# Returning the last four expert tiles' rows by products with 0/1 matrices on TensorE

## The chip, the core and the metric

The kernel runs on one core of a Trainium2 chip. The core has TensorE (PE in the profile; its weight loads are PEld), VectorE (DVE), ScalarE (ACT), GpSimd (POOL) and SyncE (SP), each with an instruction queue of its own that is worked off in order, and 16 DMA engines. Engines wait for each other by semaphores. The metric is the time of one execution on the device, in microseconds.

## The reference

The input is `x` of 8 x 512 tokens with 128 values. What is computed, cut to what matters:

```python
x = layernorm(x + attention(x, W_Q, W_K, W_V))        # causal, one head, per batch of 512
logits = (x @ gate_w + gate_b) / 0.9                  # 8 experts, the best two are kept
probs = softmax(masked logits)
h = gelu(x @ w1[e] + b1[e])                           # 128 -> 512
y = h @ w2[e] + b2[e]                                 # 512 -> 128
out = sum over the token's two experts of probs * y
out = layernorm(out) * ln_g + ln_b
x = layernorm(x + out)
```

## The kernel before

**Stages.** Eight batches of 512 tokens (four token tiles of 128 each, 32 in all, `TB = 4`) go through attention, normalisation and gating in `step(b)`. A token's row of 128 values (with its gate value and its row number in `returned`) is scattered by GpSimd into the region of each of its two experts in the DRAM tensor `slots` (`dispatch`). Then the experts' work goes on in `J = 71` tiles of 128 rows: 8192 rows are 64 tiles, and 7 more are needed because an expert's last tile may be partly filled.

**A tile j.** SyncE loads it from `slots` (`load_slots`). PE transposes it (L480) three tiles ahead (`AHEAD`), DVE's `copy_slots(j)` copies out two one-column values and the transposed tile (L822 to L824) and so lets `expand(j)` start (L548: four fp32 products, each of which the profile shows as two passes). ACT's `gelu(j)` follows, then PE's `contract(j)` four tiles later (`LAG`; L556 the bias, L559 four products of two passes), then DVE's `weigh(j)` (L1048), which multiplies by the gate and writes the result to `y`, a ring of 16 tiles that lies in the tensor `x` (the profile writes `x` for it). GpSimd's `give_back(j)` (L1267) scatters the 128 rows to `returned` in DRAM, at two places k = 0, 1 for a token's two experts. `contract(j)` waits for `h_ready` and for `y_ready` of tile j-4.

**Order of the tiles.** A table worked out on DVE in `first_table` and `rest_table` says which expert and rows each tile has. `PARTS = (4, 6, 7, 8)` are borders in batches: all rows of the first 4 batches are in the first 39 tiles, of the first 6 in 55, of 7 in 63, and of all 8 in 71 (`WHOLE`). With four borders and eight experts the vectors of `rest_table` have 32 elements, and `passed` has 46 x 32 = 1472, on one partition. Its links run on DVE between the tile copies of tiles 8 to 15 (`body(1)`).

**The end.** When all of a batch's rows are back (`wait_whole`), SyncE loads its two contributions (`load_pair`, `pair<-returned`), and DVE adds them (`add_pair`, L1063), takes statistics, and with ACT does two layernorms. For batches 0 to 5 this is cut into units (`FINAL`) that DVE does between the copies and weighings of tiles 46 to 70. Then come the weighings of tiles 67 to 70, and after them `last_steps()` with batches 6 and 7. SyncE's queue at the end is: `wait_whole(2)`, `load_pair(6)`, `wait_whole(3)`, `load_pair(7)`, then the five stores of the output. `contract(67)` to `contract(70)` are PE's last work:

```python
            e = expert_numbers(J, LAG)
            for s in range(LAG):
                contract(J - LAG + s, (J - LAG + s) % UNROLL, e[s]).then_inc(step_done, 1)
```

GpSimd makes the constants at the start; DVE and SyncE wait for all of them (`const_ready`, `NCONST`).

Of the kernel before, what the change touches and what calls it, by code (L numbers as in the profile page):

```python
# [11 lines left out]
ALU = mybir.AluOpType  # L12
# [3 lines left out]
P = 128  # L16
FIRST = 4
UNROLL = 8
LAG = 4
# [10 lines left out]
def moe_block(nc, emb, W_Q, W_K, W_V, gate_w, gate_b, w1, b1, w2, b2, ln_g, ln_b, out):  # L30
    B, S, D = emb.shape
    E, _, F = w1.shape
# [9 lines left out]

    PARTS = (4, 6, 7, 8)
    NP = len(PARTS)
    REGION = N + P
    SLOTS = REGION * E + (E - 1) * P
    J = N * TOPK // P + E - 1
    FULL = FIRST * TB * TOPK - (E - 1)  # L50
    WHOLE = [b * TB * TOPK + E - 1 for b in PARTS]
    REST = J - FULL
    BODIES = -(-J // UNROLL)
    LAST = J - (BODIES - 1) * UNROLL
# [10 lines left out]
    with ctx:  # L65
        def sb(name, shape, dt=F32):
            return ctx.enter_context(nc.sbuf_tensor(name, shape, dt))

        def sem(name):
            return ctx.enter_context(nc.semaphore(name))  # L70
# [87 lines left out]


        EARLY = 4 * TB  # L160
        pair = sb("pair", [P, TOPK, NT, D])
        sum_stats = sb("sum_stats", [P, NT, 6])
        sum_moments = sb("sum_moments", [P, NT, 2])
# [11 lines left out]
        def psT(s):  # L175
            return ps_of_step[(s - AHEAD) % 4][:, 0:P]
# [2 lines left out]
            return ps_of_step[(s + LAG) % 4][:, P:P + D]  # L179

        prefix_psum = A1[:, P:P + (TB + 1) * E]

        const_ready = sem("const_ready")
        ones_ready = sem("ones_ready")
# [21 lines left out]
        pads_known = sem("pads_known")  # L206
        dispatched = [sem(f"dispatched{g}") for g in range(2)]
        padded_out = sem("padded_out")
        emptied = sem("emptied")
        bias_loaded, bias_ready = sem("bias_loaded"), sem("bias_ready")  # L210
        b1_psum, b1_ready = sem("b1_psum"), sem("b1_ready")
        slot_loaded = [sem(f"slot_loaded{s}") for s in range(UNROLL)]
# [10 lines left out]
        late_ready = {b: sem(f"late_ready{b}") for b in (4, 5, 6, 7)}  # L223
        stored = sem("stored")

        NCONST, FIRST_CONST = 13 + B, 4
        UNITS = 3
        UNIT = [(0, 1), (2,), (3,)]
        block = ctx.enter_context(nc.Block())
# [23 lines left out]
        def _(sp):  # L253
# [67 lines left out]
                             w2[e].rearrange("(c p) d -> p c d", p=P)).then_inc(ew_loaded, 16)  # L321
            sp.wait_ge(const_ready, NCONST)
            sp.dma_start(slots[REGION * E:SLOTS, :].rearrange("(j p) w -> p j w", p=P), empty[:, E:BLOCKS, :]).then_inc(emptied, 16)
            for b in range(B - 2):
                copy_rows(b)
            sp.wait_ge(numbers_ready, 1)
# [61 lines left out]
        def _(pe):  # L388
# [162 lines left out]
            def contract(j, s, e):  # L551
                pe.wait_ge(h_ready, j + 1)
                if not isinstance(j, int) or j > 3:
                    pe.wait_ge(y_ready, j - 3)
                o = psY(s)
                nc.tensor.matmul(o, one_hot(e), bias[:], start=True, stop=False)  # L556
                for c in range(FC):
                    w2_c = w2_all[:].bitcast(U8)[:, 4 * c * D:][:, bass.ds(e[0], 4 * D)].bitcast(F32)
                    m = nc.tensor.matmul(o, h[:, s % RING, c * P:(c + 1) * P], w2_c, start=False, stop=(c == FC - 1))  # L559
                return m  # L560

            def expert_numbers(first, n):
                _, e = nc.values_load_multi_w_load_instructions(expert_of[0:1, bass.ds(first, n)],
                                                                engines=[mybir.EngineType.PE], min_val=0, max_val=E - 1,
                                                                skip_runtime_bounds_check_because="table_link() computes 0 .. E - 1")
                return [(pe.snap(k * (4 * FC * D)), pe.snap(k * (2 * P))) for k in e]
# [30 lines left out]
            e = expert_numbers(J, LAG)  # L597
            for s in range(LAG):
                contract(J - LAG + s, (J - LAG + s) % UNROLL, e[s]).then_inc(step_done, 1)

        @block.scalar
        def _(act):
# [172 lines left out]
        def _(dve):  # L775
# [41 lines left out]
            def copy_slots(j, s):  # L817
                if isinstance(j, int) and j < AHEAD:
                    dve.wait_ge(first_psum, j + 1)
                else:  # L820
                    dve.wait_ge(step_done, j - (AHEAD - 1))
                vec.tensor_copy(slot_back[:, bass.ds(j, 1)], slot_x[:, s % UNROLL, BACK:ROW])  # L822
                vec.tensor_copy(slot_gate[:, j % (2 * UNROLL):j % (2 * UNROLL) + 1], slot_x[:, s % UNROLL, GATE:BACK]).then_inc(slot_read, 1)
                vec.tensor_copy(slot_xT[:, s % RING, :], psT(s)).then_inc(slotT_ready, 1)  # L824

            def norm_and_choose(b, norm=True, choose=True, route=None, table=False):

# [66 lines left out]
            def route_link(b, q):  # L894

                tiles, buf = slice(b * TB, (b + 1) * TB), b % 2
                so_far = running[:, buf, :] if b else first_place[:]
                if q == 0:
                    dve.wait_ge(route_psum, b + 1)
                    vec.tensor_tensor(place[:].rearrange("p (t e) -> p t e", e=E),  # L900
                                      prefix_psum[:, 0:TB * E].rearrange("p (t e) -> p t e", e=E),
                                      so_far.rearrange("p (a e) -> p a e", a=1).broadcast_to([P, TB, E]), ALU.add)
                    vec.tensor_tensor(running[:, 1 - buf, :], prefix_psum[:, TB * E:], so_far, ALU.add).then_inc(route_read, 1)
                elif q == 1:
                    if b + 1 in PARTS:
                        k = PARTS.index(b + 1)
                        vec.tensor_copy(totals[:, k * E:(k + 1) * E], running[0:1, 1 - buf, :])
                    vec.tensor_tensor(picked_place[:], place[:].rearrange("p (a m) -> p a m", a=1).broadcast_to([P, TOPK, TB * E]),
                                      chosen[:, buf, :, :, :].rearrange("p k t e -> p k (t e)"), ALU.mult)
                elif q == 2:  # L910
                    vec.tensor_reduce(slot_f[:], picked_place[:].rearrange("p k (t e) -> p (k t) e", e=E), AX.X, ALU.add)
                    dve.wait_ge(egap_ready, b + 1)
                    vec.tensor_scalar(rows[:, 0, tiles, GATE], egap[:, tiles], -0.5, 0.5, ALU.mult, ALU.add)
                else:
                    vec.tensor_copy(slot_of[:, b, :], slot_f[:])
                    vec.tensor_scalar(rows[:, 1, tiles, GATE], egap[:, tiles], 0.5, 0.5, ALU.mult, ALU.add).then_inc(dispatch_ready, 1)  # L916
# [143 lines left out]
            def add_pair(b):  # L1060
                tiles = slice(b * TB, (b + 1) * TB)
                dve.wait_ge(pair_loaded[b], 16 * TOPK)
                vec.tensor_tensor(pair[:, 0, tiles, :], pair[:, 0, tiles, :], pair[:, 1, tiles, :], ALU.add)  # L1063
# [84 lines left out]
            def take_moments(b):  # L1148
                dve.drain()
                take_stats(b)  # L1150
                dve.drain()
                aggregate(b).then_inc(aggregated, 1)

            def last_steps():
                for q in range(finished_by(J), len(FINAL)):
                    final_unit(q)
                add_pair(6)
                take_moments(6)
                finish_root(2)
                centre_times_g(6)  # L1160
                finish_root(3)
                dve.drain()
                times_rstd_plus_x(6)
                take_moments(6)
                add_pair(7)
                take_moments(7)
                finish_root(4)
                centre_times_g(7)
                finish_root(5)
                dve.drain()  # L1170
                times_rstd_plus_x(7)
                take_moments(7)
                finish_root(6)
                dve.drain()
                for t in range(7 * TB + LAST_ACT, 8 * TB):
                    m = vec.tensor_scalar(pair[:, 1, t, :], pair[:, 0, t, :], sum_rstd[:, t:t + 1], sum_shift[:, t:t + 1],
                                          ALU.mult, ALU.add)
                m.then_inc(late_ready[7], 1)
# [41 lines left out]
        def _(pool):  # L1220
# [19 lines left out]
            for b in range(B):  # L1240
                g_.iota(rows[:, :, b * TB:(b + 1) * TB, BACK], [[N, TOPK], [1, TB]], base=b * S, channel_multiplier=TB,
                        allow_small_or_imprecise_dtypes=True).then_inc(const_ready, 1)
            g_.memset(expert_of[:], 0).then_inc(const_ready, 1)
            g_.memset(bias[:], 0.0).then_inc(const_ready, 1)
            g_.memset(empty[:], 0.0).then_inc(made, 1)
            g_.memset(by_expert[:], 0.0).then_inc(made, 1)
# [18 lines left out]
            def give_back(j):  # L1265
                pool.wait_ge(y_ready, j + 1)
                g_.indirect_dma_start(returned, bass.IndirectOffsetOnAxis(ap=slot_back[:, j:j + 1], axis=0),  # L1267
                                      y[:, j % Y_RING, :], None).then_inc(y_returned[j % Y_RING], 16)

            for b in range(B):  # L1270
                if b == B - 1:
                    for j in range(RETURNS_AHEAD):
                        give_back(j)
                pool.wait_ge(dispatch_ready, b + 1)
                pool.wait_ge(rows_copied[b], 16)
                for t in range(TB):
                    dispatch(b, t)
            for j in range(RETURNS_AHEAD, J):
                give_back(j)


# [24 lines left out]
```

## Time and profile before

| what | us |
|---|---|
| median of 3 runs | 269.65 |
| lowest and highest run | 269.62, 270.47 |
| span of the profiled execution | 269.3 |
| PE busy in it | 233.3 (87%) |
| DVE busy | 171.8 (64%) |
| ACT busy | 179.3 (67%) |
| POOL busy | 142.7 (53%) |

Of the profiled execution only the span, from its first to its last instruction, is recorded; the runs' times hold in addition what lies around it. A busy share is an average over stages with different limits: PE has 87% although it does nothing in the last 20 us. The page cuts the span into 40 slices of 6.7 us; each digit is the busy share in tenths.

### The profile page before, as it was taken

Reading aid. Unit: us, or ns where it says so; the run is one execution under the profiler, and the core shown is the slowest. Engines: PE = TensorE matmul, PEld = TensorE weight load, DVE = VectorE, ACT = ScalarE, POOL = GpSimd, SP = SyncE. Lnnn points to the kernel's source line nnn. Section 1 sums busy time; section 2 is a strip of 40 time slices with the busy share of each in tenths; the row PEclk is TensorE's granted clock in tenths of the full one; section 3 lists DMA queues with packets and bytes.
Section 4 is the critical chain, followed back from the end, with each engine's and each line's share of the span. In section 5 each row is a group of like instructions: output and inputs, shape, how many; then the busy total and the mean of one; then the engine's idle time right before and its main releaser. Section 6 shows DMA issues by size and latency. Waiting matters only on the chain.

```text
span 269.3 us, 7291 instructions
## 1 busy us (share of the span) xinstructions
PE 233.3 (87%) x1867; PEld 213.1 (79%) x1868; DVE 171.8 (64%) x952; ACT 179.3 (67%) x524; POOL 142.7 (53%) x165
## 2 busy tenths in 40 slices
PE   2798998999999877899999999999999999998000
PEld 2547786788788757899999999999999999998000
DVE  0044668688888886458832333355568999899854
ACT  2255766678676578788787565655655996689931
POOL 8300006547776777777877775456444545446400
PEclk9999999999999797999999999999999999999655
DMA  4999012123121553315567776758689676913193
GB/s 117 276 337 319 12 40 68 53 60 102 49 90 62 129 136 114 101 61 121 127 162 213 210 225 178 220 161 232 197 268 348 206 232 156 304 57 119 39 300 90
DMA packets 44800, 42.36 MB, mean 157 GB/s; under 512 B 5440, under 2 KB 33520, under 8 KB 44768
## 3 DMA queue, kind: packets, MB, share of 16 engines
q1 hardware_dynamic: 40448, 33.10, 44.0%
q0 software_dynamic: 4320, 8.92, 9.5%
q8 instruction: 10, 0.16, 0.3%
q14 instruction: 22, 0.18, 0.2%
HBM read 27.89 MB, written 12.01 MB: 148 GB/s over the span
## 4 chain that ended last, share of the span: by engine, by line
PE 51%; DVE 15%; DMA 9%; ACT 8%; issue 5%; SPq 4%; DVEq 3%; ACTq 1%; POOL 1%; POOLq 0%
PE bank L559 14%; PE bank L548 13%; PE bank L413 6%; DMA pair<-returned 5%; PE bank L440 4%; DMA returned<-x,slot_back 3%; PE bank L399 3%; ACT rows L623 2%; DVEq L1128 2%; PE bank L461 2%; PE bank L404 2%; DVE sum_stats L1067 2%; ACT probs L631 2%; PE bank L428 2%; SPq L296 2%
## 5 line engine op out<-in xcount | busy, mean ns | idle before, releaser
L694 ACT ACTIVATE h<-bank,b_cols 128x128 f32<-128x128 f32 x284 | 80.7, 372 | 39.1 <-PE bank L548 38.1
L1267 POOL DMA_INDIRECT returned<-x,slot_back x71 | 70.8, 998 | 52.3 <-DVE x L1048 45.0
L1262 POOL DMA_INDIRECT slots<-rows,slot_of x64 | 63.7, 996 | 57.3 <-DVE rows L916 39.0
L559 PE MATMUL bank<-w_all,h 128*128 x568 | 78.6, 282 | 0.0
L548 PE MATMUL bank<-slot_xT,w_now 128*128 128x128 f32 x568 | 76.4, 278 | 0.0
L548 PEld LDWEIGHTS bank<-slot_xT,w_now 128*128 128x128 f32 x568 | 70.5, 195 | 0.0
L559 PEld LDWEIGHTS bank<-w_all,h 128*128 128x128 f32 x568 | 69.0, 192 | 0.8
L822 DVE CAST slot_back<-slot_x 128x1 uint32<-128x1 f32 x71 | 10.4, 147 | 43.1 <-PE bank L548 43.0
L781 DVE TENSOR_REDUCE negmax<-bank 128x1 f32<-128x128 f32 (+3 forms) x32 | 14.7, 484 | 20.4 <-PE bank L414 20.0
L440 PEld LDWEIGHTS bank<-v,probsT 128*128 128x128 f32 x160 | 20.6, 200 | 5.7 <-issue 3.8
L1048 DVE TENSOR_SCALAR x<-bank,slot_gate 128x128 f32<-128x128 f32 x71 | 23.9, 340 | 0.0
L413 PE MATMUL bank<-xT,gT 128*128 128x128 f32 (+3 forms) x64 | 23.5, 491 | 0.0
L440 PE MATMUL bank<-v,probsT 128*128 128x128 f32 x160 | 22.2, 288 | 0.3 <-ACT probsT L618 0.3
L824 DVE COPY slot_xT<-bank 128x128 f32<-128x128 f32 x71 | 19.8, 279 | 0.1
L480 PE MATMUL bank<-ident,slot_x 128*128 128x128 f32 x71 | 19.5, 279 | 0.4 <-issue 0.4
L631 ACT ACTIVATE probs<-bank,negmax 128x128 f32<-128x128 f32 (+3 forms) x32 | 16.3, 515 | 4.2 <-DVE negmax L781 4.2
L623 ACT ACTIVATE rows<-z,shift,rstd 128x128 f32<-128x128 f32 x32 | 13.2, 484 | 5.9 <-DVE shift L889 5.9
L686 ACT ACTIVATE w_now<-w_all 128x512 f32 x24 | 15.4, 647 | 2.1 <-issue 2.0
L699 ACT ACTIVATE pair<-pair,sum_shift,sum_rstd 128x128 f32<-128x128 f32 x38 | 16.1, 495 | 0.9 <-DVE sum_shift L1056 0.9
L556 PE MATMUL bank<-bias,by_expert 128*128 128x128 f16 x71 | 15.6, 219 | 0.0
L618 ACT ACTIVATE probsT<-bank 128x384 f32<-128x384 f32 (+1 forms) x24 | 11.7, 527 | 5.4 <-PE bank L428 5.4
L1067 DVE BATCH_NORM_STATS2 sum_stats<-pair 128x6 f32<-128x128 f32 x64 | 14.0, 280 | 1.4
(151 smaller groups left out, 301.6 us busy)
## 6 DMA issues: line engine op xcount, KB each, us to landing
w_now<-in_L_ffn_w_dram SPq DMA_DIRECT2D x47, 256.0 KB, 3.3
slot_x<-slots SPq DMA_DIRECT2D x71, 65.0 KB, 2.7
w_all<-in_L_ffn_w_dram SPq DMA_DIRECT2D x16, 256.0 KB, 5.8
pair<-returned SPq DMA_DIRECT2D x16, 256.0 KB, 3.1
x<-n_L_attn_embeddings_dram SPq DMA_DIRECT2D x8, 256.0 KB, 4.1
rows<-rows SPq DMA_DIRECT2D x8, 256.0 KB, 2.8
returned<-x,slot_back POOLq DMA_INDIRECT x71, 3.6
slots<-rows,slot_of POOLq DMA_INDIRECT x64, 2.3
```

Source lines behind the costliest of these rows:

```text
L413: nc.tensor.matmul(score[i], gT[:, i * P:(i + 1) * P], xT[:, 0:(i + 1) * P], start=True, stop=False)
L440: m = nc.tensor.matmul(O[:, i * P:(i + 1) * P], probsT[:, o:o + P], v[:, j, :], start=(j == 0), stop=(j == i))
L480: return nc.tensor.transpose(psT(s), slot_x[:, s, 0:D], ident[:])
L548: m = nc.tensor.matmul(o, w1_now[:, s, cols], slot_xT[:, s % RING, :], start=True, stop=True)
L559: m = nc.tensor.matmul(o, h[:, s % RING, c * P:(c + 1) * P], w2_c, start=False, stop=(c == FC - 1))
L631: m = nc.scalar.activation(probs[:, OFF[i]:OFF[i + 1]], score[i], ACT.Exp, bias=negmax[:, col], accum_out=rowsum[:, col])
L694: m = nc.scalar.activation(h[:, s % RING, cols], bank_[:, cols], ACT.Gelu, bias=b1_cols[:, c:][:, bass.ds(first, 1)])
L824: vec.tensor_copy(slot_xT[:, s % RING, :], psT(s)).then_inc(slotT_ready, 1)
L1048: vec.tensor_scalar(y[:, j % Y_RING, :], psY(s), slot_gate[:, j % (2 * UNROLL):j % (2 * UNROLL) + 1], None, ALU.mult).then_inc(y_ready, 1)
L1067: vec.bn_stats(sum_stats[:, t, :], pair[:, 0, t, :])
L1262: g_.indirect_dma_start(slots, bass.IndirectOffsetOnAxis(ap=slot_of[:, b, c:c + 1], axis=0), rows[:, k, b * TB + t, :], None).then_inc(dis ...
L1267: g_.indirect_dma_start(returned, bass.IndirectOffsetOnAxis(ap=slot_back[:, j:j + 1], axis=0), y[:, j % Y_RING, :], None).then_inc(y_retur ...
```

## The change

Only rows of the last batch's second half (token tiles 30 and 31) can be in the last four tiles, once there is a border behind token tile 29. `PARTS` is now in half batches, (8, 12, 14, 15, 16), so `WHOLE` is (39, 55, 63, 67, 71), and `ENDING = 67`. The tables grow with the number of borders: 40 elements instead of 32, `passed` 46 x 40 = 1840.

- Tiles 67 to 70 aren't scattered any more. `wait_whole(3)`, ahead of `load_pair(7)`, now waits for the returns of tiles 0 to 66.
- For each of them DVE makes a 0/1 matrix `perm` of 128 x 256 in `copy_slots`: does this row belong to that token of the last 256? For it there is a constant `home` (an iota on GpSimd) and a column `far`.
- PE multiplies `perm` with the tile of `y`, two products of 128x128 for a tile, and adds all four tiles up in two places of PSUM (`gather`).
- SyncE writes zeros into the rows of `returned` of token tiles 30 and 31 at the start (`blanked`), since some of them are now written by no scatter. GpSimd waits for that before it dispatches the last batch.
- DVE adds the two sums from PSUM to the last two token tiles behind `add_pair(7)`.

```diff
-    PARTS = (4, 6, 7, 8)
+    HALF = TB // 2
+    PARTS = (4 * 2, 6 * 2, 7 * 2, 7 * 2 + 1, 8 * 2)
-    WHOLE = [b * TB * TOPK + E - 1 for b in PARTS]
+    WHOLE = [b * HALF * TOPK + E - 1 for b in PARTS]
+    ENDING = WHOLE[-2]
...
+        home_psum = (A1[:, 0:D], S01[:, 0:D])
...
             sp.dma_start(slots[REGION * E:SLOTS, :].rearrange("(j p) w -> p j w", p=P), empty[:, E:BLOCKS, :]).then_inc(emptied, 16)
+            for k in range(TOPK):
+                last_rows = returned[k * N + (B - 1) * S:k * N + B * S, :].rearrange("(p t) d -> p t d", p=P)
+                sp.dma_start(last_rows[:, HALF:TB, :], empty[:, 0:HALF, 0:D]).then_inc(blanked, 16)
...
+            def gather(k):
+
+                pe.wait_ge(y_ready, ENDING + k + 1)
+                for t in range(HALF):
+                    m = nc.tensor.matmul(home_psum[t], perm[:, k, t * P:(t + 1) * P], y[:, (ENDING + k) % Y_RING, :],
+                                         start=(k == 0), stop=(k == LAG - 1))
+                if k == LAG - 1:
+                    m.then_inc(gathered, 1)
...
                 contract(J - LAG + s, (J - LAG + s) % UNROLL, e[s]).then_inc(step_done, 1)
+                if s:
+                    gather(s - 1)
+            gather(LAG - 1)
...
+                ending = isinstance(j, int) and j >= ENDING
+                if ending:
+                    at = slot_x[:, s % UNROLL, BACK:ROW]
+                    vec.tensor_scalar(far[:, j - ENDING:j - ENDING + 1], at, float(N), -float(N), ALU.is_ge, ALU.mult)
                 vec.tensor_copy(slot_xT[:, s % RING, :], psT(s)).then_inc(slotT_ready, 1)
+                if ending:
+                    dve.drain()
+                    vec.tensor_scalar(perm[:, j - ENDING, :], home[:], far[:, j - ENDING:j - ENDING + 1], at,
+                                      ALU.subtract, ALU.is_equal)
...
                 add_pair(7)
+                dve.drain()
+                dve.wait_ge(gathered, 1)
+                for t in range(HALF):
+                    late = pair[:, 0, 7 * TB + HALF + t, :]
+                    vec.tensor_tensor(late, late, home_psum[t], ALU.add)
                 take_moments(7)
...
+            g_.iota(home[:], [[1, HALF], [TB, P]], base=N - S + HALF, **small).then_inc(const_ready, 1)
...
+                    pool.wait_ge(blanked, 16 * TOPK)
...
-            for j in range(RETURNS_AHEAD, J):
+            for j in range(RETURNS_AHEAD, ENDING):
                 give_back(j)
```

In the rows of the order, a line of `kernel.py` is followed by the operation, what is written and what is read; `bank` is PSUM. This is DVE before, from the add of batch 5 (a final unit) over the copies and weighings of two tiles, 67 and 68 being copied:

```order
L1063 TENSOR_TENSOR pair<-pair 128x512
L822 CAST slot_back<-slot_x 128x1
L823 COPY slot_gate<-slot_x 128x1
L824 COPY slot_xT<-bank 128x128
L1048 TENSOR_SCALAR x<-bank,slot_gate 128x128
L1067 BN_STATS sum_stats<-pair 128x6 x4
L1071 BN_AGGR sum_moments<-sum_stats 128x2 x4
```

And the same piece of DVE's queue after:

```order
L1097 TENSOR_TENSOR pair<-pair 128x512
L845 CAST slot_back<-slot_x 128x1
L846 COPY slot_gate<-slot_x 128x1
L850 TENSOR_SCALAR far<-slot_x 128x1
L851 COPY slot_xT<-bank 128x128
L854 TENSOR_SCALAR perm<-home,far,slot_x 128x256
L1082 TENSOR_SCALAR x<-bank,slot_gate 128x128
L1101 BN_STATS sum_stats<-pair 128x6 x4
L1105 BN_AGGR sum_moments<-sum_stats 128x2 x4
```

Two instructions (L850, L854) stand in the copy of tile 67, and in the same way in those of 68, 69 and 70; the weighing (L1082) stands behind them.

PE before, its last three contractions from the last product of `contract(67)` on (L556 the bias, L559 the products, ISA and REGISTER_ALU the registers for them):

```order
L559 MATMUL bank<-w_all,h 128x128
L556 ISA
L556 MATMUL bank<-bias,by_expert 128x128
L559 ISA
L559 MATMUL bank<-w_all,h 128x128
L559 REGISTER_ALU
L559 MATMUL bank<-w_all,h 128x128
L559 REGISTER_ALU
L559 MATMUL bank<-w_all,h 128x128
L559 REGISTER_ALU
L559 MATMUL bank<-w_all,h 128x128
L556 ISA
```

PE after, from the last product of `contract(68)` over `gather(0)` (L577) to the start of `contract(70)`:

```order
L568 MATMUL bank<-w_all,h 128x128
L577 MATMUL bank<-x,perm 128x128 x2
L565 ISA
L565 MATMUL bank<-bias,by_expert 128x128
L568 ISA
L568 MATMUL bank<-w_all,h 128x128
...
L568 MATMUL bank<-w_all,h 128x128
L577 MATMUL bank<-x,perm 128x128 x2
L565 ISA
```

Before, a contraction followed the other; now `gather(0)` stands ahead of `contract(69)`, `gather(1)` ahead of `contract(70)`, and the last two gathers at the end.

## Rows read from the trace of the kernel before

**Rows 1.** The page's 40 slices, busy tenths of PE and DVE.
```profile
PE   2798998999999877899999999999999999998000
DVE  0044668688888886458832333355568999899854
```

**Rows 2.** Chain that ended last, in order of time: start us, us, what.
```profile
248.22 0.35 DVE x L1048
...
248.58 0.96 POOL returned L1267
...
252.37 2.24 DMA returned<-x,slot_back
...
255.34 3.14 DMA pair<-returned
```

**Rows 3.** Timeline of DVE, 239 to 269 us: start, us, engine, line, operation.
```profile
239.23 0.34 DVE L1048 TENSOR_SCALAR x<-bank,slot_gate 128x128 f32<-128x128 f32 x1
239.66 1.14 DVE L1094 SCALAR_TENSOR_TENSOR pair<-pair,sum_moments,lng 128x128 f32<-128x128 f32 x4
...
241.36 0.15 DVE L822 CAST slot_back<-slot_x 128x1 uint32<-128x1 f32 x1
...
241.48 0.28 DVE L824 COPY slot_xT<-bank 128x128 f32<-128x128 f32 x1
...
243.17 0.35 DVE L1048 TENSOR_SCALAR x<-bank,slot_gate 128x128 f32<-128x128 f32 x1
...
247.99 1.09 DVE L1048 TENSOR_SCALAR x<-bank,slot_gate 128x128 f32<-128x128 f32 x4
249.00 0.68 DVE L1063 TENSOR_TENSOR pair<-pair 128x512 f32<-128x512 f32 x1
...
255.30 0.38 DVE L1071 BATCH_NORM_AGGREGATE sum_moments<-sum_stats 128x2 f32<-128x6 f32 x4
258.50 0.69 DVE L1063 TENSOR_TENSOR pair<-pair 128x512 f32<-128x512 f32 x1 [2.82 <-DMA pair<-returned]
...
265.78 0.60 DVE L1176 TENSOR_SCALAR pair<-pair,sum_rstd,sum_shift 128x128 f32<-128x128 f32 x2
```

**Rows 4.** Instructions of the tile passed: line, count, ns min/median/max, when, form.
```profile
L948 DVE TENSOR_TENSOR passed<-passed,skip x1: 355/355/355, 82.6 to 82.6; 1x200 f32<-1x200 f32 x1
...
L986 DVE TENSOR_TENSOR passed<-passed,skip x1: 1678/1678/1678, 127.7 to 127.7; 1x1472 f32<-1x1472 f32 x1
```

**Rows 5.** Timeline of DVE, around 133 us, two tile copies.
```profile
131.64 0.13 DVE L822 CAST slot_back<-slot_x 128x1 uint32<-128x1 f32 x1
...
134.24 0.15 DVE L822 CAST slot_back<-slot_x 128x1 uint32<-128x1 f32 x1 [0.67 <-PE bank L548]
```

**Rows 6.** Timeline, first 18 us: GpSimd's last constant, DVE's first use of all.
```profile
8.12 1.09 POOL L1254 TENSOR_SCALAR_AFFINE_SELECT by_expert<-by_expert 128x1024 f16<-128x1024 f16 x1
...
17.63 0.22 DVE L1017 TENSOR_SCALAR bias_f<-bias_f 8x128 f32<-8x128 f32 x1
```

**Rows 7.** Timeline of PE, around 102 us and from 243 us to its end.
```profile
102.12 1.91 PE L548 MATMUL bank<-slot_xT,w_now 128*128 128x128 f32 x8
...
243.09 1.06 PE L548 MATMUL bank<-slot_xT,w_now 128*128 128x128 f32 x8
243.98 0.22 PE L556 MATMUL bank<-bias,by_expert 128*128 128x128 f16 x1
...
244.99 0.22 PE L556 MATMUL bank<-bias,by_expert 128*128 128x128 f16 x1
...
247.20 1.15 PE L559 MATMUL bank<-w_all,h 128*128 x8
```

**Rows 8.** Windows of 1 us: us, PE busy (count), granted clock, DMA share, GB/s.
```profile
101.00:102.00 1.00, 0.29 (x6) 0.73 0.46 93
...
248.00:249.00 1.00, 0.35 (x4) 1.00 0.19 66
...
251.00:252.00 1.00, 0.00 (x0) 0.83 0.20 66
```

More of the change, by code:

```diff
@@ L160, in moe_block @@
         EARLY = 4 * TB
+        home = sb("home", [P, HALF * P])
+        far = sb("far", [P, J - ENDING])
+        perm = sb("perm", [P, J - ENDING, HALF * P])
         pair = sb("pair", [P, TOPK, NT, D])
@@ L208, in moe_block @@
         padded_out = sem("padded_out")
-        emptied = sem("emptied")
+        emptied, blanked, gathered = sem("emptied"), sem("blanked"), sem("gathered")
         bias_loaded, bias_ready = sem("bias_loaded"), sem("bias_ready")
@@ L224, in moe_block @@
         stored = sem("stored")
-        NCONST, FIRST_CONST = 13 + B, 4
+        NCONST, FIRST_CONST = 14 + B, 4
         UNITS = 3
@@ L560, in contract @@
                 return m
+            assert J - ENDING == LAG
+            def gather(k):
[5 more added lines that the diff above has]
+                    m.then_inc(gathered, 1)
             def expert_numbers(first, n):
@@ L904, in route_link @@
                 elif q == 1:
-                    if b + 1 in PARTS:
-                        k = PARTS.index(b + 1)
+                    if 2 * b + 1 in PARTS:
+                        k = PARTS.index(2 * b + 1)
+                        vec.tensor_copy(totals[:, k * E:(k + 1) * E], place[0:1, HALF * E:(HALF + 1) * E])
+                    if 2 * b + 2 in PARTS:
+                        k = PARTS.index(2 * b + 2)
                         vec.tensor_copy(totals[:, k * E:(k + 1) * E], running[0:1, 1 - buf, :])
```

## The prediction

> **What bounds the kernel now.** I read the 40 slices first [rows 1]: TensorE (PE) is at 9 tenths or more from about 110 us to 248 us and then has nothing; VectorE (DVE) fills up from 190 us on and carries the last 20 us. So there are two stretches. In the first, what another engine does is free as long as PE gets no gap; in the second, DVE's own chain and a DMA round trip set the time. The chain that ended last shows the round trip [rows 2]: DVE weighs the last tiles (248.22), GpSimd (POOL) issues the last four scatters one after another from 248.58, the last lands 2.24 us after 252.37, SyncE loads the last batch's rows (255.34, 3.14 us), and DVE adds them at 258.50. The timeline of DVE [rows 3] shows what this costs: 2.82 us of idle time ahead of the add at 258.50. For the rest of the end, from 239 to 255.7 us, its rows follow each other with hardly a wait. That is the thing to hold on to: a round trip of 10 us is hidden but for 2.82 us, and it is hidden behind DVE's work, so DVE work that is put ahead of it is not hidden.
>
> **The middle and the front.** The fifth border makes the vectors of rest_table 40 wide instead of 32, and its large operations 1840 columns instead of 1472. From 355 ns at 200 columns to 1678 ns at 1472 [rows 4] a column is 1.04 ns, so each of the three large ones grows by 0.38 us, and some small ones a little: 1.3 us of DVE in tiles 8 to 15. The tile copies are late there already: the one at 134.24 has waited for PE, two steps of 2.0 us before it would be 130.2, and that copy stands at 131.64, 1.4 us late [rows 5], while PE stays at 9 in that slice [rows 1]. A copy may come from the end of expand(j-3) to the start of expand(j), three steps less 0.9 us, so 5.1 us, for 0.6 us of work; 2.7 us late still fits. Cost nothing; without that cover up to 1.3 us. The iota of `home` (256 columns) stands in POOL's queue ahead of memsets and selects that end at 9.2 us, and DVE goes past its wait for the constants at 17.63 [rows 6]: an 8 us cover for well under 1 us. The two DMAs that blank rows of `returned` stand in SyncE's queue between the blanking of `slots` and its wait for the first normalised rows, and POOL's wait for them comes just before the last batch is dispatched, tens of us later. Both nothing; without cover, two issues of SyncE.
>
> **DVE at the end, ahead of the last weighings.** The order of the changed kernel puts `far`, a drain and `perm` into each of the four copies of tiles 67 to 70, the last of which is the one at 241.36 [rows 3]. Per tile: `far` is one column, and the one-column copies there start 0.06 us apart (241.36 to 241.48 is two). The drain makes `perm` wait for the end of the 128-column copy and a restart: the copy lasts 0.28, and over a drain the next instruction starts 0.09 after the end (239.23 + 0.34 to 239.66), so 0.37 where the weighing now starts 0.20 behind the copy: 0.17 more. `perm` is a TENSOR_SCALAR of 128x256 with two scalars from SBUF; the nearest row is L1176, 128x128 with two such scalars, two in 0.60 us, of which the mean is 0.34, so they start 0.26 apart. With 128 more columns at 1.04 ns it holds DVE for 0.39. Sum 0.62 a tile, **2.5 us** for four; at the least, if the second 128 columns were free, 2.0, and at most 2.6. No wait on that stretch swallows it, so the block of the last four weighings moves from 247.99 to about 250.5.
>
> L1176 reads SBUF and is as long as the weighing L1048, which reads PSUM (0.34, [rows 3]), so I see no double rate in it. The Trainium skill (VectorE: DVE Perf Modes, The perf-mode tier table) has fp32 `tensor_scalar` from SBUF at twice the rate; by that the further 128 columns would cost half, and the four tiles some 2.2 us, as an estimate.
>
> PE feels part of this. The transposed rows of tile 70 come at 243.7 instead of 241.8, so expand(70) starts 0.6 us late (before: 243.09, [rows 7]); contract(67) follows at 244.7; contract(68) needs the weighing of tile 64, which moves from 243.17 to 245.7 [rows 3], and runs from 246.1 to 247.1. ScalarE's gelus follow a root that waits for DVE and move by some 2 us too, the last to about 249 (before, contract(70), which needs it, ran from 247.1). None of this reaches the end by itself.
>
> **The new wait in PE's queue.** I expect this to decide. PE's order is now contract(67), contract(68), gather(0), contract(69), gather(1), contract(70), gather(2), gather(3). gather(0) waits until tile 67 is weighed, and DVE comes to that only after its final units, at 250.5. Before, all four contractions were done at 248.35 while DVE was still busy, and DVE took the four results in one go, 1.01 us from 247.99 to the add at 249.00 [rows 3, 7]. Now contract(69) and contract(70) stand behind gather(0), PE idle from 247.1, though they need nothing of it; and DVE's weighings of 69 and 70, ahead of all of last_steps, wait for them. Chain from 250.5: weighing of 67 0.35; signal and start of PE 0.12 (POOL starts 0.01 after the weighing in [rows 2]; 0.1 allowed for the weights, an estimate); gather(0), 2 products of two passes each, 4 x 0.112 = 0.45 (eight passes of L548 take 0.89, 243.09 to 243.98); contract(69) 1.0 (243.98 to 244.99); gather(1) 0.45; contract(70) to its result 1.15; weighing of 70 and the step to the add 0.3. Together 3.8 us, where the block took 1.0: **2.8 us** more at full clock. Bounds: 2.3 (gathers at half that price) and 3.3 (a further 0.25 us of restart at each gather). The add of batch 6 moves from 249.00 to 254.3, by 5.3 us.
>
> **The clock.** PE would sit idle from 247.1 to 251, 3.9 us. The table of windows [rows 8] shows what happens: the last matmul ended at 248.35, and the granted clock fell within 251 to 252 (0.83), 3.3 us later; at 101 to 102, with PE busy for 0.29 of the us, it fell too. So I expect the low level, half of the full one (1.2 of 2.4 GHz), before or during the chain. Eight passes of L548 at the low level span 1.91 us (102.12) against 1.06 at the high one [rows 7], 0.1 us more a pass; the 24 passes of gather(0), contract(69), gather(1) and contract(70) cost 2.5 us more if all run low, and nothing if the clock falls after them. The fall may come in their midst, and in the slices the clock is back soon after each dip. I take **1.6 us**, between the ends.
>
> **What goes, and what is added behind.** Tiles 67 to 70 no longer go through POOL and DRAM. The load of batch 7 now follows tile 66: weighed by 249.2, scattered 2.24 later, then 0.7 and 3.14 as in [rows 2], landed by 255.5. DVE reaches its add at 255.7 + 5.3 = 261.0 or later: the load is hidden with 5 us to spare, and the **2.8 us** of idle time are gone. The last gather is done by about 257 at the low clock, hidden too. Behind the add come a drain (0.1) and two 128x128 additions from PSUM (0.2 apart, 0.3 for the last, like a copy from PSUM): **0.6 us**. The rest to the end is the same work.
>
> **Sum.** + 2.5 + 2.8 + 1.6 - 2.8 + 0.6 = + 4.7 us. The profiled execution has a span of 269.3 us; the median of the runs is 269.65, 0.35 more for what lies around it, which stays. 269.65 + 4.7 = 274.4 us. With the low ends (2.0, 2.3, 0, 0.5) it is 271.7, with the high ones (2.6, 3.3, 2.5, 0.7) 276.0.
>
> **Rivals.**
> 1. The clock holds, all else as above: 269.65 + 3.1 = 272.8. For it: 3.9 us of idle is hardly more than the 3.3 that the clock held before. Chance 0.20.
> 2. Faster. DVE reaches the weighing of 67 before PE has ended contract(68), so gather(0) waits for nothing; PE then does the same list with three gathers more (+ 0.9), the add of batch 6 moves by 0.6, and the 2.82 us are gained for that and the two additions: 269.65 - 2.8 + 0.6 + 0.6 = 268.0. It decides itself at 247.1: DVE's final units would have to be over by then and not at 250.5. Against it: before the change they end at 247.99, with four finished tiles waiting. Chance 0.05.
> 3. The new DVE work falls into gaps and the clock holds: 269.65 + 2.8 - 2.8 + 0.6 = 270.3. Against it: there are no such gaps. Chance 0.06.
> 4. The middle isn't covered: the longer table delays a copy past its expand and PE loses up to 1.3 us more: 275.7. Against it: 2.7 us late where 4.5 fit. Chance 0.05.
> 5. The load of batch 7 still comes last, though tile 66 is its last row. It would have to land 5 us later than worked out; 269.7. Chance 0.02.
> The forecast, with a low clock for part of the chain, has 0.62.
>
> **Numbers.** 274.4 us; the range takes in rival 1 and the ends of the terms: 271.7 to 276.0. About 0.3% (0.8 us) is what a measurement of this kernel tells from no change: faster 0.05 (rival 2), within it 0.08 (3, 5), slower 0.87 (the rest).
>
> **What would show it.** In the profile after: four TENSOR_SCALAR on perm of 128x256, 0.41 to 0.48 us each; the weighing of tile 67 at about 250.5; PE idle some 4 us ahead of the first product with perm, released by DVE; the last weighings spread over 3 us or more and waiting for PE; no wait of DVE for pair<-returned ahead of the last add; the clock at 0.5 somewhere in 249 to 256. It would be wrong if the four weighings still followed each other at 0.25 us, if DVE still waited for the load of batch 7, or if PE showed gaps between 110 and 235 us.

## The result, and the profile after

| | before | changed |
|---|---|---|
| median of the runs beside each other, us | 270.42 | 274.37 |
| span of the profiled execution, us | 269.3 | 272.9 |
| ratio, 95% interval | | 1.0133 (1.0098 to 1.0168) |

The changed kernel is slower by 1.0 to 1.7%, 2.6 to 4.5 us. The ratio leaves out executions in which the device was disturbed, so it lies below that of the medians, and since two of the profiles below (the border alone, PE kept busy) are of such executions, only distances within their last 40 us are used. A second set of runs of the changed kernel gave 1.0121 (1.0043 to 1.0200). In all its runs the time is 1.8 us more than the span, so the 0.35 us that the prediction put around the span compared two different executions; it added to the median, so the sum doesn't hang on it.

The end, in DVE's timeline of the changed kernel, the rows that answer to [rows 3]; columns are start, duration, engine, line, operation, count, and in brackets the idle time before it and who ended it:

```profile
234.24 0.15 DVE L845 CAST slot_back<-slot_x 128x1 uint32<-128x1 f32 x1
...
234.36 0.14 DVE L850 TENSOR_SCALAR far<-slot_x 128x1 f32<-128x1 f32 x1
234.42 0.28 DVE L851 COPY slot_xT<-bank 128x128 f32<-128x128 f32 x1
234.80 0.41 DVE L854 TENSOR_SCALAR perm<-home,far,slot_x 128x256 f32<-128x256 f32 x1
235.13 0.34 DVE L1082 TENSOR_SCALAR x<-bank,slot_gate 128x128 f32<-128x128 f32 x1
...
249.39 0.58 DVE L1082 TENSOR_SCALAR x<-bank,slot_gate 128x128 f32<-128x128 f32 x2
252.77 0.35 DVE L1082 TENSOR_SCALAR x<-bank,slot_gate 128x128 f32<-128x128 f32 x1 [2.80 <-PE bank L568]
254.60 0.35 DVE L1082 TENSOR_SCALAR x<-bank,slot_gate 128x128 f32<-128x128 f32 x1 [1.48 <-PE bank L568]
254.87 0.68 DVE L1097 TENSOR_TENSOR pair<-pair 128x512 f32<-128x512 f32 x1
...
261.22 0.66 DVE L1097 TENSOR_TENSOR pair<-pair 128x512 f32<-128x512 f32 x1
261.95 0.49 DVE L1204 TENSOR_TENSOR pair<-pair,bank 128x128 f32<-128x128 f32 x2
262.51 0.87 DVE L1101 BATCH_NORM_STATS2 sum_stats<-pair 128x6 f32<-128x128 f32 x4
...
269.35 0.60 DVE L1215 TENSOR_SCALAR pair<-pair,sum_rstd,sum_shift 128x128 f32<-128x128 f32 x2
```

The idle time of 2.82 us ahead of the last L1063 add in [rows 3] is gone: its successor at 261.22 waits for nothing. But the four weighings that stood in one row there are two, then one after 2.80 us of waiting for PE, then one after 1.48 us more.

PE's timeline shows whom DVE waits for, and for whom PE waited first (L577 is `gather`, L565 and L568 a contraction):

```profile
245.15 0.23 PE L565 MATMUL bank<-bias,by_expert 128*128 128x128 f16 x1
245.26 1.15 PE L568 MATMUL bank<-w_all,h 128*128 x8
249.76 1.04 PE L577 MATMUL bank<-x,perm 128*128 128x128 f32 x4 [3.35 <-DVE x L1082]
250.60 0.31 PE L565 MATMUL bank<-bias,by_expert 128*128 128x128 f16 x1
250.71 2.02 PE L568 MATMUL bank<-w_all,h 128*128 x8
252.52 1.04 PE L577 MATMUL bank<-x,perm 128*128 128x128 f32 x4
253.37 0.24 PE L565 MATMUL bank<-bias,by_expert 128*128 128x128 f16 x1
253.45 1.11 PE L568 MATMUL bank<-w_all,h 128*128 x8
254.40 1.32 PE L577 MATMUL bank<-x,perm 128*128 128x128 f32 x8
```

`contract(68)` ends at 246.41; PE stands 3.35 us in front of `gather(0)`; then `contract(69)` takes 1.92 us to the next group instead of 1.0, and only `contract(70)` runs at the usual rate. The windows of 1 us (PE busy, count, granted clock, DMA share, GB/s) say why:

```profile
248.00:249.00 1.00, 0.00 (x0) 1.00 0.19 66
249.00:250.00 1.00, 0.24 (x2) 0.99 0.16 57
250.00:251.00 1.00, 1.00 (x6) 0.50 0.03 8
...
252.00:253.00 1.00, 1.00 (x7) 0.50 0.80 303
253.00:254.00 1.00, 1.00 (x9) 0.80 0.45 172
254.00:255.00 1.00, 1.00 (x10) 1.00 0.73 209
```

The clock was still at its upper level for nearly all of 249 to 250, fell to the lower one (0.50) just after the first gather had begun at 249.76, and was back for most of `contract(70)`.

From these the 3.6 us between the spans can be laid out, stretch by stretch between the same instructions of both kernels:

| stretch | before | changed | difference |
|---|---|---|---|
| start to the copy of tile 67 | 235.13 | 234.24 | - 0.9 |
| copy of tile 67 to the block of the last weighings | 12.86 | 15.15 | + 2.3 |
| block to the add of batch 6 | 1.01 | 5.48 | + 4.5 |
| add of batch 6 to the add of batch 7 | 9.50 | 6.35 | - 3.15 |
| add of batch 7 to its statistics | 0.76 | 1.29 | + 0.5 |
| statistics to L1176, now L1215 | 6.52 | 6.84 | + 0.3 |
| to the end of the span | 3.5 | 3.55 | 0 |

(In the kernel before, the copy of tile 67 is the L822 that starts at 235.13, right after the add of batch 5.) The - 0.9 is not the change's: how long the front takes differs between executions; in the profiles here the copy of tile 67 starts anywhere from 232.7 to 237.6, and in the second profile of the changed kernel itself at 232.71 instead of 234.24. The 0.3 us behind the statistics are mostly a gap of 0.41 us ahead of a DVE instruction that the profile gives to no releaser.

### The profile page after: what moved, and what is told of

It reads as the page before. It is cut to its first block, busy times and chain, and to the rows that moved or that the text cites. A ratio compares the mean times of both kernels' runs of the same rounds, so it can differ in the third digit from the quotient of the medians.

```text
span 272.9 us, 7338 instructions
## 1 busy us (share of the span) xinstructions
PE 236.4 (87%) x1883; PEld 216.1 (79%) x1884; DVE 175.6 (64%) x963; ACT 179.7 (66%) x524; POOL 140.0 (51%) x162
## 4 chain that ended last, share of the span: by engine, by line
PE 52%; DVE 18%; ACT 8%; DMA 7%; DVEq 5%; issue 5%; SPq 4%; ACTq 1%
PE bank L568 15%; PE bank L557 13%; PE bank L422 6%; PE bank L449 4%; DMA pair<-returned 3%; PE bank L408 3%; DVEq L1162 3%; DVE sum_stats L1101 3%; DMA returned<-x,slot_back 3%; ACT rows L646 2%; PE bank L470 2%; PE bank L413 2%; DVE pair L1128 2%; DVE pair L1133 2%; ACT probs L654 2%
## 5 line engine op out<-in xcount | busy, mean ns | idle before, releaser
L1307 POOL DMA_INDIRECT returned<-x,slot_back x67 | 67.1, 1002 | 51.9 <-DVE x L1082 45.8
L1302 POOL DMA_INDIRECT slots<-rows,slot_of x64 | 64.5, 1008 | 56.3 <-DVE rows L950 38.0
L568 PE MATMUL bank<-w_all,h 128*128 x568 | 79.8, 284 | 0.0
L557 PE MATMUL bank<-slot_xT,w_now 128*128 128x128 f32 x568 | 77.2, 280 | 0.1
L568 PEld LDWEIGHTS bank<-w_all,h 128*128 128x128 f32 x568 | 69.9, 194 | 1.0
L1082 DVE TENSOR_SCALAR x<-bank,slot_gate 128x128 f32<-128x128 f32 x71 | 24.1, 341 | 4.3 <-PE bank L568 4.3
L449 PEld LDWEIGHTS bank<-v,probsT 128*128 128x128 f32 x160 | 19.6, 192 | 5.7 <-issue 3.8
L422 PE MATMUL bank<-xT,gT 128*128 128x128 f32 (+3 forms) x64 | 22.6, 476 | 0.0
L449 PE MATMUL bank<-v,probsT 128*128 128x128 f32 x160 | 21.1, 279 | 0.3 <-ACT probsT L641 0.3
L565 PE MATMUL bank<-bias,by_expert 128*128 128x128 f16 x71 | 15.7, 221 | 0.1
```

Source lines behind the costliest of these rows:

```text
L422: nc.tensor.matmul(score[i], gT[:, i * P:(i + 1) * P], xT[:, 0:(i + 1) * P], start=True, stop=False)
L449: m = nc.tensor.matmul(O[:, i * P:(i + 1) * P], probsT[:, o:o + P], v[:, j, :], start=(j == 0), stop=(j == i))
L557: m = nc.tensor.matmul(o, w1_now[:, s, cols], slot_xT[:, s % RING, :], start=True, stop=True)
L1082: vec.tensor_scalar(y[:, j % Y_RING, :], psY(s), slot_gate[:, j % (2 * UNROLL):j % (2 * UNROLL) + 1], None, ALU.mult).then_inc(y_ready, 1)
L1302: g_.indirect_dma_start(slots, bass.IndirectOffsetOnAxis(ap=slot_of[:, b, c:c + 1], axis=0), rows[:, k, b * TB + t, :], None).then_inc(dis ...
```

## The experiments

Each kernel is compared with the kernel before on the same chip. The third column of the table at the end is the time from the start of the block of the last weighings to the add of batch 6 in its profile.

### Gathers behind the last contraction

```diff
-                if s:
-                    gather(s - 1)
-            gather(LAG - 1)
+            for k in range(LAG):
+                gather(k)
```

> The changed kernel with all four gathers behind contract(70), nothing else moved. Queue theory (contract(69) and contract(70) were late only because gather(0) stood ahead of them and waited for DVE): the four weighings follow each other again at 0.25 us, 1.0 us from the first to the add of batch 6 where the changed kernel took 5.5, so the span falls by about 4.4 us, to some 268.5 by the changed kernel's profile, and the kernel comes to within 1 us of the kernel before. DVE theory (the work on perm and the additions are the loss): less than 1 us is gained. The clock falls, but behind the contractions.

Ratio 1.0026 (0.9993 to 1.0059), span 268.5. DVE's timeline:

```profile
249.44 1.09 DVE L1081 TENSOR_SCALAR x<-bank,slot_gate 128x128 f32<-128x128 f32 x4
250.45 0.68 DVE L1096 TENSOR_TENSOR pair<-pair 128x512 f32<-128x512 f32 x1
...
256.80 0.66 DVE L1096 TENSOR_TENSOR pair<-pair 128x512 f32<-128x512 f32 x1
257.53 0.48 DVE L1203 TENSOR_TENSOR pair<-pair,bank 128x128 f32<-128x128 f32 x2
```

The block starts where it did in the changed kernel (249.44, there 249.39) and the add of batch 6 comes 1.01 us later instead of 5.48: 4.5 us less, as the queue theory had it, and the same sums are made by the same products. So the larger loss was the order of PE's queue. All four gathers take 2.05 us behind the contractions and end long before DVE needs them at 257.5:

```profile
249.81 2.05 PE L577 MATMUL bank<-x,perm 128*128 128x128 f32 x16 [0.20 <-DVE x L1081]
```

Over all runs the difference is smaller than in the two profiles: the ratios 1.0133 and 1.0026 are 1.1% or 2.9 us apart. The profiled execution of the changed kernel is 0.6 us above the mean of the runs that its ratio counts, and that with the gathers last 0.8 us below the mean of its own, so some 1.4 of the 4.4 us between the spans belong to these two executions. The 4.5 us of the block stand in the profiles; how long the block was in the executions without a profile isn't known.

### The border alone, and the border with perm

> The kernel before with the fifth border, the constant home and the two blanking DMAs only: all 71 tiles are scattered, no perm, no gather. Both theories: the three large operations of the table take 2.06 instead of 1.68 us, PE shows no gap for them, and the time is that of the kernel before within 0.5 us. If the middle is not covered it is 1 us or more above.

Ratio 1.0008 (0.9983 to 1.0034). In the changed kernel's own profile the three large operations take 2.06 us (1840 columns; 1.68 for 1472 in [rows 4]), and the windows between 110 and 140 us show PE without a gap:

```profile
110.00:120.00 10.00, 10.00 (x96) 9.93 (x95) 5.63 (x41) 7.27 (x24) 7.56 (x9) 1.00 0.20 62
120.00:130.00 10.00, 10.00 (x92) 9.94 (x91) 8.78 (x32) 8.33 (x27) 8.47 (x6) 1.00 0.58 127
130.00:140.00 10.00, 10.00 (x92) 9.94 (x91) 6.12 (x29) 8.40 (x27) 7.56 (x9) 1.00 0.48 128
```

(Each row is the stretch, its length, busy us and count of PE, PEld, DVE, ACT and POOL, the clock, DMA share, GB/s.) Border, constant and blanking cost nothing that can be measured.

To this the next kernel adds `far`, drain and `perm` in the four copies, used by nobody:

> The same as the one with the border only, with far and perm made on DVE for tiles 67 to 70 (the result is used by nobody). The perm work should cost 4 x 0.57 us on DVE ahead of the last weighings, which moves the last scatters and so the load of batch 7: 2.3 us above the border alone. DVE theory would have the larger part of the loss here (3 us or more); if the work fell into gaps it would be 0.

Ratio 1.0096 (1.0062 to 1.0131), against 1.0008: 0.9% or 2.4 us for the work on `perm`. In its profile the block of the last weighings starts at 249.41, 15.17 us behind the copy of tile 67 (234.24) where the kernel before took 12.86, and the wait for the load of batch 7 is as large as ever, because it moved with the weighings:

```profile
249.41 1.09 DVE L1079 TENSOR_SCALAR x<-bank,slot_gate 128x128 f32<-128x128 f32 x4
...
259.93 0.69 DVE L1094 TENSOR_TENSOR pair<-pair 128x512 f32<-128x512 f32 x1 [3.09 <-DMA pair<-returned]
```

### PE kept busy in the gap

```diff
+                if s == 1:
+                    for _ in range(15):
+                        nc.tensor.matmul(A1[:, 3 * P:4 * P], ident[:], ident[:], start=True, stop=True)
                 if s:
                     gather(s - 1)
```

> The changed kernel with 15 idle products (30 passes, 3.4 us) on PE between contract(68) and gather(0), so that PE is not idle there. Clock theory: the clock stays at 1.0 through the gathers, contract(69) takes 1.0 instead of 1.9 us and the chain from the weighing of 67 to the add falls from 5.5 to 3.8 us: 1.6 us below the changed kernel. If the length of the chain had another cause than the clock: no change.

Ratio 1.0081 (1.0047 to 1.0116), against 1.0133 and 1.0121 of the changed kernel; the intervals overlap, so the ratios alone don't settle it. The stretch does, in one profile of this kernel against two of the changed one. (The end of this profile lies 3.4 us later because its front took longer; only the distance counts. From the copy of tile 67 to the block it takes 15.16 us and from add to add 6.35, as the changed kernel does, 15.15 and 6.35.)

```profile
249.65 3.51 PE L622 MATMUL bank<-ident 128*128 128x128 f32 x30
...
252.79 0.58 DVE L1085 TENSOR_SCALAR x<-bank,slot_gate 128x128 f32<-128x128 f32 x2
254.92 0.35 DVE L1085 TENSOR_SCALAR x<-bank,slot_gate 128x128 f32<-128x128 f32 x1 [1.55 <-PE bank L568]
256.37 0.35 DVE L1085 TENSOR_SCALAR x<-bank,slot_gate 128x128 f32<-128x128 f32 x1 [1.10 <-PE bank L568]
256.63 0.68 DVE L1100 TENSOR_TENSOR pair<-pair 128x512 f32<-128x512 f32 x1
```

256.63 - 252.79 = 3.84 us, with the granted clock at 1.00 in each us from 249 to 257, where the changed kernel took 5.48. So of the 4.47 us that the block lost, 2.83 are the order of the queue at full clock, and 1.64 the clock.

### Each gather one contraction later

```diff
-                if s:
-                    gather(s - 1)
+                if s > 1:
+                    gather(s - 2)
+            gather(LAG - 2)
             gather(LAG - 1)
```

> Each gather one contraction later than in the changed kernel: contract(67), (68), (69), gather(0), contract(70), gather(1), (2), (3). Queue theory: only contract(70) stands behind gather(0); the chain from the weighing of 67 to the add is 0.35 + 0.12 + 0.45 + 1.15 + 0.3 = 2.4 us at full clock and up to 3.7 at the low one, where the changed kernel took 5.5 and the kernel with the gathers last 1.0: 1.8 to 3.1 us below the changed kernel. If it were a matter of how much PE does at the end and not of the order: no change, since the work is the same.

Ratio 1.0063 (1.0021 to 1.0105), span 271.0. In DVE's timeline:

```profile
250.58 0.84 DVE L1083 TENSOR_SCALAR x<-bank,slot_gate 128x128 f32<-128x128 f32 x3
252.70 0.35 DVE L1083 TENSOR_SCALAR x<-bank,slot_gate 128x128 f32<-128x128 f32 x1 [1.29 <-PE bank L568]
252.97 0.68 DVE L1098 TENSOR_TENSOR pair<-pair 128x512 f32<-128x512 f32 x1
```

From the block (250.58) to the add (252.97) it is 2.39 us: one contraction behind the gather instead of two, and the granted clock was 1.00 in each us from 246 to 255. At full clock the length of the block follows the number of contractions that stand behind the waiting gather: 1.0 us with none, 2.4 with one, 3.8 with two.

### perm on GpSimd

The two instructions leave `copy_slots`, and GpSimd makes the same from the same slots; the gathers are behind the contractions. First behind its scatters of tiles 63 to 66:

```diff
+            def make_perm(k):
+                i, s = divmod(ENDING + k, UNROLL)
+                at = slot_x[:, s, BACK:ROW]
+                pool.wait_ge(slot_loaded[s], i * 16 + 16)
+                g_.tensor_scalar(far[:, k:k + 1], at, float(N), -float(N), ALU.is_ge, ALU.mult).then_inc(perm_ready, 1)
+                pool.wait_ge(perm_ready, 2 * k + 1)
+                g_.tensor_scalar(perm[:, k, :], home[:], far[:, k:k + 1], at, ALU.subtract, ALU.is_equal).then_inc(perm_ready, 1)
...
                 give_back(j)
+                if j >= ENDING - 4:
+                    make_perm(j - ENDING + 4)
```

> All gathers behind contract(70), and far and perm made on GpSimd between its last four scatters instead of in DVE's copies. Queue theory with the DVE work as the second term: DVE's last weighing block comes 4 x 0.57 = 2.3 us earlier than with the gathers last and perm on DVE (268.5), so the span is about 266.2, some 3 us or 1.1% below the kernel before, if GpSimd is done with perm 3 before DVE needs the sums and the scatter of tile 66 is not late. Rival: the load of batch 7 becomes the last thing again (a wait of DVE for pair<-returned ahead of the last add), then only part is gained; or GpSimd's perm takes so long that gathered comes last.

Ratio 0.9991 (0.9955 to 1.0028), span 268.1: the gain did not come, and the rival was right. GpSimd's timeline, up to its last scatter, that of tile 66:

```profile
246.96 1.06 POOL L1300 DMA_INDIRECT returned<-x,slot_back  x1 [0.17 <-issue]
248.10 0.59 POOL L1316 TENSOR_SCALAR far<-slot_x 128x1 f32<-128x1 f32 x1
248.80 1.24 POOL L1318 TENSOR_SCALAR perm<-home,far,slot_x 128x256 f32<-128x256 f32 x1
250.21 1.06 POOL L1300 DMA_INDIRECT returned<-x,slot_back  x1 [0.17 <-issue]
```

Tile 66 was weighed at 245.6 and scattered at 250.2. With 1.25 us for `perm`, 0.25 to 0.6 for `far` and the steps between, GpSimd's queue was the late one, and DVE waited again:

```profile
256.38 0.69 DVE L1090 TENSOR_TENSOR pair<-pair 128x512 f32<-128x512 f32 x1 [1.78 <-DMA pair<-returned]
```

Then the same behind the scatters of tiles 59 to 62 (`if ENDING - 8 <= j < ENDING - 4: make_perm(j - ENDING + 8)`):

> Gathers last, far and perm on GpSimd, but behind the scatters of tiles 59 to 62, where GpSimd still idles about 1 us between two scatters, instead of behind 63 to 66. With the perms late, the scatter of tile 66 started at 250.2, 4.6 us after its weighing, and DVE waited 1.78 us for the load of batch 7. If that queue was the whole of what was lost, the wait is gone and the span is some 1.8 to 2.0 us shorter, 266.2 (1.1% below the kernel before). Rival: DVE still waits for pair<-returned, since the scatter itself is late or the load slow; then 267 to 268.

Ratio 0.9947 (0.9927 to 0.9968), span 267.1: the one version here that beats both kernels, by 0.5% or 1.4 us, and no wait is left ahead of the add of batch 7:

```profile
247.81 1.09 DVE L1075 TENSOR_SCALAR x<-bank,slot_gate 128x128 f32<-128x128 f32 x4
248.82 0.68 DVE L1090 TENSOR_TENSOR pair<-pair 128x512 f32<-128x512 f32 x1
...
255.41 0.68 DVE L1090 TENSOR_TENSOR pair<-pair 128x512 f32<-128x512 f32 x1
```

It is half of what was expected. The load is no longer waited for, but from the copy of tile 67 (234.36) to the block (247.81) DVE took 13.45 us, 0.6 more than the kernel before (12.86) and 0.45 more than with the perms late (233.91 to 246.91, 13.0). Two rows stand out, both beside a `perm` on GpSimd (237.64 to 239.0 and 240.66 to 241.9): four L1121 in 1.36 us and L1083 in 0.41 us, where the same instructions took 1.14 and 0.18 with the perms late:

```profile
237.09 1.36 DVE L1121 SCALAR_TENSOR_TENSOR pair<-pair,sum_moments,lng 128x128 f32<-128x128 f32 x4
...
240.84 0.41 DVE L1083 SCALAR_TENSOR_TENSOR sum_shift<-sum_moments,sum_rstd 128x24 f32<-128x24 f32 x1
```

The Trainium skill (GPSIMD Engine Reference, Specifications) says that GpSimd shares its SBUF interfaces with VectorE and that they contend when a DVE instruction has two SBUF inputs, which both of these have. The rows agree with that: the two differences, 0.22 and 0.23 us, are the 0.45; both lengths are there again in the next kernel, with the same place for `perm`; and the statistics (L1094), which read one tensor, keep their 0.87 us beside the perms at 234.65 and 243.64. But no kernel was made to take that cause apart from others, so it is argued, not shown.

Last, the same place for `perm` with the gathers between the contractions again:

> The same place for perm on GpSimd, but with the gathers between the contractions as in the changed kernel: the queue order alone, without DVE's extra work. Queue theory: DVE comes to its last weighings 2.3 us earlier than in the changed kernel and then waits for PE as there, 3.8 us at full clock and up to 6.3 at the low one from the weighing of 67 to the add: some 270.5 of span, about 4.2 us above the kernel with the gathers last. If the order only hurts because DVE is late by perm, this is within 1 us of it.

Ratio 1.0020 (0.9984 to 1.0056), span 271.1. Its DVE is as early as with the gathers last (block at 247.56), and then:

```profile
247.56 0.58 DVE L1076 TENSOR_SCALAR x<-bank,slot_gate 128x128 f32<-128x128 f32 x2
250.93 0.35 DVE L1076 TENSOR_SCALAR x<-bank,slot_gate 128x128 f32<-128x128 f32 x1 [2.78 <-PE bank L569]
252.78 0.35 DVE L1076 TENSOR_SCALAR x<-bank,slot_gate 128x128 f32<-128x128 f32 x1 [1.50 <-PE bank L569]
253.04 0.68 DVE L1091 TENSOR_TENSOR pair<-pair 128x512 f32<-128x512 f32 x1
```

5.48 us again, without any `perm` on DVE. The spans are 4.0 us apart (4.2 were expected); the ratios are 0.7% or 2.0 us apart, less than the one profile says. The runs of this kernel spread from 269.2 to 274.8.

### The changed kernel once more

> The changed kernel itself beside these two on the same chip, to have its ratio over more runs. By its profile 272.9 us of span, 1.3% above the kernel before.

Ratio 1.0121 (1.0043 to 1.0200), span 271.4, 5.47 us from the block to the add. The low clock lay elsewhere in this profile: the first gather still ran at the upper level (0.71 us for its four passes, against 1.04 in the first profile), the granted clock was 0.58 in the us from 249 to 250 and 0.50 up to 252, and `contract(70)` was slowed as well as `contract(69)`. PE's pause was the same, 3.34 us.

### All of them

| kernel | ratio to before | block to add of batch 6, us | idle ahead of the add of batch 7, us |
|---|---|---|---|
| before | 1 | 1.01 | 2.82 |
| changed | 1.0133 | 5.48 | 0 |
| changed, again | 1.0121 | 5.47 | 0 |
| changed, PE kept busy | 1.0081 | 3.84 | 0 |
| gathers one later | 1.0063 | 2.39 | 0 |
| gathers last | 1.0026 | 1.01 | 0 |
| border only | 1.0008 | 1.04 | 2.85 |
| border and perm | 1.0096 | 1.01 | 3.09 |
| gathers last, perm on GpSimd late | 0.9991 | 1.01 | 1.78 |
| gathers last, perm on GpSimd early | 0.9947 | 1.01 | 0 |
| gathers between, perm on GpSimd early | 1.0020 | 5.48 | 0 |

## Why the prediction was right, and where its steps missed

The time (274.4 forecast, 274.37 median) is closer than its terms deserve, and that is luck. The forecast was + 4.7 us on a base of 269.65. Against the kernel before on the same chip the ratio gives + 2.6 to + 4.5 (its second set of runs + 1.2 to + 5.4), the medians + 3.95, the spans + 3.6 of which the front took - 0.9. The base, on the other hand, was 0.8 us too low: the six runs beside the changed kernel have a median of 270.42. The two errors cancel. The direction, the new wait and the fall of the clock behind it were right for the reasons given.

- **The new wait in PE's queue.** Forecast 2.8 us more at full clock; 2.83 in the kernel with PE kept busy; and moving the same gathers behind the contractions brought the block back to 1.01 us. PE's idle time ahead of the first gather was 3.35 us and not 3.9, since the block started at 249.4 and not 250.5 and `contract(68)` ended at 246.4.
- **The clock.** Forecast 1.6 us, a value picked between the ends 0 and 2.5; that 1.64 came out is luck. That the clock costs this much is shown by the kernel that kept PE busy, by one profile of it. How long the clock holds once PE stops is less regular than the one row of 3.3 us from which the prediction took it: see below.
- **perm on DVE.** The step that was mis-sized. The prediction took 0.39 us for each `perm`, because L1176 is as long as the weighing from PSUM and so showed "no double rate". It is 0.41 us long for 256 columns and holds DVE for 0.33 (234.80 to 235.13), where 128 columns are 0.34 long: 128 more columns cost 0.07 us, half the 0.13 of the single rate. The Trainium skill (VectorE: DVE Perf Modes, The perf-mode tier table) has fp32 `tensor_scalar` from SBUF at twice the rate. These rows agree with it, and the estimate by it, 2.2 us, was nearer to the measured 2.3 than the 2.5 that I took. What hid the double rate in L1176 is worked out, not tested: the copy from PSUM lasts 0.28 us and the weighing, the same with one scalar, 0.34, so a scalar seems to add some 0.06, and L1176 has two where the weighing has one. An equal duration of two different forms is not evidence of an equal rate.
- **What goes.** 2.8 us of idle time forecast; 3.15 gone, the idle time and 0.3 beside it, most of it ahead of the reciprocal that waited 0.16 us for a root at 252.62 and now finds it ready. No wait for the load of batch 7, as said: it was issued by 251.0 and took 2.8 us to land, some 7 us before DVE's add.
- **The two additions.** 0.6 forecast, 0.53 measured.
- **The rest of the end.** "The same work" missed a gap of 0.41 us ahead of L1133 at 265.93, which is in the profiles of all kernels that have both `perm` on DVE and the gathers (261.51 with the gathers last) and neither in that of the border with perm nor in those with `perm` on GpSimd. What it is stays open.
- **The middle and the front.** Forecast nothing; PE without a gap, 1.0008 for the border alone.

Of the rivals, the one on the other side (DVE in time for the gather, 268.0) did not occur, for what the prediction held against it: DVE came late, and PE waited 3.35 us for it. That the `perm` work falls into gaps is ruled out by the 2.3 us that the stretch ahead of the block grew. That the clock holds came true in neither of the two profiles of the changed kernel, but in that with the gathers one later.

## What to carry to other kernels

A wait that is put into a queue is paid by all that stands behind it: before a product is placed between others "because the engine has time", look whether its input comes from an engine that is late, and put it behind everything that needs no wait; here the same products cost 4.5 us between the contractions and nothing behind them by the profiles, and 2.9 us between the two by the runs. Work that takes a transfer off the end gains at most the wait that was left of it, 2.8 us here for a round trip of 10, and must not be put on the engine that hid the rest. And an engine with idle time is not free either: GpSimd's queue could take the 0/1 matrices only where no scatter was waited for.

## What was not expected of the hardware

- The clock fell after quite different pauses. In the changed kernel PE was idle for 3.35 us; in the one with the gathers between and perm on GpSimd for 1.88 us (246.06 to 247.94), and it was at 0.59 in 248 to 249 all the same, with 5.48 us for the block in both. With the gathers one later PE paused for 0.44 and then for 1.64 us, and the clock stayed at 1.00. So the clock can fall after a pause well below the 3.3 us of [rows 8]. Counted from PE's last product to the fall, as far as the windows of 1 us show it, it was 2.1 us in the kernel with the pause of 1.88, 3.6 in the changed kernel (246.41 to 249.98) and 4.3 in its second profile (244.90 to 249.16). What decides between them these runs don't show.
- `perm` of 128x256 takes 0.41 us on DVE and 1.25 us on GpSimd, three times as long for the same instruction.
